# Four changes at the boundaries between the stages of an eight-layer gated decoder kernel

## The diff under test

Four things are moved.

1. The constant rows of `a.kr` are written in 2 x 6 small memsets instead of two large ones, and only after the first normalised sequence is there (`s.xn`).
2. A stage's semaphores are cleared by SyncE within the next stage, at the end or near the end of its program there; the block for the clearing and its barrier are gone, but for the last stage.
3. The expert-choice stage takes its layer-norm statistics in three parts (sequence 0; 1 and 2; 3 to 7), in between the normalisations, instead of in one.
4. GpSimd doesn't wait at the end of the expert stage for its last additions to `x` in DRAM. SyncE waits for them in the top-32 attention, before it loads sequences 4 to 7. The tile `y`, the source of these additions, stays allocated until that stage ends.

```diff
@@ projecting_heads, GpSimd
                 pool.wait_ge(s.const, 1)
-                nc.gpsimd.memset(a.kr[KR:HALF], 1.0).then_inc(s.const, 1)
-                pool.wait_ge(s.const, 2)
-                nc.gpsimd.memset(a.kr[HALF + KR:P], 1.0).then_inc(s.const, 1)
-                pool.wait_ge(s.const, 3)
+                pool.wait_ge(s.xn, 1)
+                for r in range(RING):
+                    for j in range(2):
+                        rows = slice(j * HALF + KR, j * HALF + HALF)
+                        nc.gpsimd.memset(a.kr[rows, r], 1.0).then_inc(s.const, 1)
+                pool.wait_ge(s.const, 1 + 2 * RING)
@@ top_attention, SyncE
                 for n in range(B // 2, B):
+                    sp.wait_ge(g.s_added[n - B // 2], 16 * g.added)
                     sp.dma_start(batch(g.x, n), g.d_x1[n * S:n * S + S, :].rearrange("(t p) d -> p t d", p=P)
                                  ).then_inc(s.x_in, 16)
                 for n in range(1, B):
                     load_ctx(n)
+                clear_ended(sp, g)
@@ choosing, VectorE
-                for t in range(TT):
-                    last = nc.vector.bn_stats(w.stats[:, t, :], g.x[:, t, :])
-                step(last)
-                mean_rstd(nc, step, w)
+                def statistics(lo, hi):
+                    for t in range(lo * NT, hi * NT):
+                        last = nc.vector.bn_stats(w.stats[:, t, :], g.x[:, t, :])
+                    step(last)
+                    mean_rstd(nc, step, part_of(w, lo * NT, hi * NT))
+
+                statistics(0, 1)
                 for j in range(B):
+                    if j == 1:
+                        statistics(1, 3)
+                    if j == 3:
+                        statistics(3, B)
                     if j >= 2:
@@ chosen_experts
+    g.added = NG
...
-        hT, y = sb(tag + "e_hT", [P, 2, F, S]), sb(tag + "e_y", [P, 2, GB, D])
+        hT, y = sb(tag + "e_hT", [P, 2, F, S]), g.y
...
                     add_back(k)
-                for b in range(GB):
-                    pool.wait_ge(g.s_added[b], 16 * NG)
@@ stage, and two new functions
+def stage(nc, g):
+    own = ExitStack()
+    taken = []
+
+    def sem(name):
+        taken.append(own.enter_context(nc.semaphore(name)))
+        return taken[-1]
+    g.ended = g.now
+    g.now = (own, taken)
+    yield sem
+    g.ended[0].close()
+
+
+def clear_ended(sp, g):
+    for one in g.ended[1]:
+        sp.sem_clear(one)
+
+
+def clear_last(nc, g):
+    with nc.Block() as block:
+        @block.sync
+        def _(sp):
+            for one in g.now[1]:
+                sp.sem_clear(one)
+    g.now[0].close()
```

More of the change, by code:

```diff
@@ L559, in _ @@
                 pool.wait_ge(s.const, 1)
-                nc.gpsimd.memset(a.kr[KR:HALF], 1.0).then_inc(s.const, 1)
-                pool.wait_ge(s.const, 2)
-                nc.gpsimd.memset(a.kr[HALF + KR:P], 1.0).then_inc(s.const, 1)
-                pool.wait_ge(s.const, 3)
+                pool.wait_ge(s.xn, 1)
[4 more added lines that the diff above has]
+                pool.wait_ge(s.const, 1 + 2 * RING)
                 if causal:
                     nc.gpsimd.memset(a.mask_q[:], 0.0).then_inc(s.const, 1)
-                    pool.wait_ge(s.const, 4)
+                    pool.wait_ge(s.const, 2 + 2 * RING)
                     nc.gpsimd.memset(a.mask_k[:], 0.0).then_inc(s.const, 1)
-                    pool.wait_ge(s.const, 5)
+                    pool.wait_ge(s.const, 3 + 2 * RING)
                     for h in range(3):
@@ L2975, in build @@
         g.s_added = [sem_kept(f"rows_added{n}") for n in range(4)]
+        g.now = (ExitStack(), [])
         prepare(nc, g, sem_kept)
-        with stage(nc) as sem:
+        with stage(nc, g) as sem:
             channel_attention(nc, g, sem)
@@ L2981, in build @@
             g.rstd2 = l0.enter_context(nc.sbuf_tensor("x2_rstd", [P, B * NT], F32))
-            with stage(nc) as sem:
+            with stage(nc, g) as sem:
                 head_attention(nc, g, sem, "a0", "self", laid_out("a0_"), 0)
-            with stage(nc) as sem:
+            with stage(nc, g) as sem:
                 moe_layer(nc, g, sem, 0)
-        with stage(nc) as sem:
+        with stage(nc, g) as sem:
             head_attention(nc, g, sem, "a1", "causal", laid_out("a1_"), 1)
[L2988 to L2992, removed]
+        with ExitStack() as l1:
+            g.y = l1.enter_context(nc.sbuf_tensor("m1e_y", [P, 2, B // 2, D], F32))
+            with stage(nc, g) as sem:
+                moe_layer(nc, g, sem, 1)
+            with stage(nc, g) as sem:
+                top_attention(nc, g, sem)
+        with stage(nc, g) as sem:
             moe_layer(nc, g, sem, 2)
-        with stage(nc) as sem:
+        with stage(nc, g) as sem:
             head_attention(nc, g, sem, "a3", "biased", laid_out("a3_"), 3)
-        with stage(nc) as sem:
+        with stage(nc, g) as sem:
             moe_layer(nc, g, sem, 3)
+        clear_last(nc, g)
 def kernel(**inputs):
```

## The program it belongs to

```python
x = x + tanh(g_xattn[0]) * channel_attention(layernorm(x), ctx)     # 4 heads over channels
x = x + tanh(g_ffn[0])   * self_attention_and_grouped_moe(layernorm(x))   # 16 heads, 8 experts, top 2, RMS norms
x = x + tanh(g_xattn[1]) * causal_attention(layernorm(x), ctx)      # 16 heads
x = x + tanh(g_ffn[1])   * expert_choice_moe(layernorm(x))          # each of 8 experts takes its 128 best tokens
x = x + tanh(g_xattn[2]) * top32_attention(layernorm(x), ctx)       # keeps the 32 best scores of a row
x = x + tanh(g_ffn[2])   * sparse_moe(layernorm(x))                 # 8 experts, top 2, and a shared one
x = x + tanh(g_xattn[3]) * biased_attention(layernorm(x), ctx)      # 16 heads, with biases
x = x + tanh(g_ffn[3])   * deepseek_moe(layernorm(x))               # 16 experts, top 4

# expert_choice_moe
probs = softmax(einsum('bsd,ed->bse', x, choice_w)); G, I = top_k(swapaxes(probs, -1, -2), 128)
x_in  = x gathered by I;  h = silu(x_in @ w1[e]);  x_mlp = h @ w2[e]
out   = zeros_like(x).at[b_idx, I].add(G[..., None] * x_mlp)
```

## The kernel as it stood

| | us |
|---|---|
| measured time, median of 3 (lowest to highest) | 3784.15 (3778.78 to 3789.24) |
| the profiled execution's own time / its span | 3783.0 / 3781.3 |
| TensorE busy | 3270.7 (86%) |
| VectorE busy | 2248.8 (59%) |
| ScalarE busy | 1496.5 (40%) |
| GpSimd busy | 860.1 (23%) |
| mean granted TensorE clock | 0.924 of full speed |

### One profiled run, no edit

How to read it: one execution, slowest core, us unless ns; L and a number is a source line. 1 busy time by engine, 2 the same in 40 slices (tenths; PEclk the granted TensorE clock), 3 DMA queues, 4 the chain that set the end, 5 groups by cost and what they waited for, 6 DMA issues and landing times. The chain is left out here.

```text
span 3781.3 us, 59884 instructions
## 1 busy us (share of the span) xinstructions
PE 3270.7 (86%) x21158; PEld 2124.3 (56%) x21158; DVE 2248.8 (59%) x5457; ACT 1496.5 (40%) x2151; POOL 860.1 (23%) x1125
## 2 busy tenths in 40 slices
PE   5698999799999868999479889789969999938993
PEld 5542333378888735665446556578844333337882
DVE  5889888533214376776521189753378988655334
ACT  0145777522233235666112123233324777704441
POOL 0100000011123210000056533034320000036636
PEclk9898999899999988999589999889988999959997
DMA  6173343122256244332534310124526222136766
GB/s 223 56 217 101 108 107 101 53 91 90 71 174 224 94 129 129 84 73 53 178 58 93 56 58 18 53 97 147 155 95 173 66 59 65 36 118 201 244 205 191
DMA packets 280828, 429.70 MB, mean 114 GB/s; under 512 B 45862, under 2 KB 204646, under 8 KB 279142
## 3 DMA queue, kind: packets, MB, share of 16 engines
q1 hardware_dynamic: 174934, 246.62, 22.7%
q0 software_dynamic: 38912, 92.32, 8.7%
q10 hardware_dynamic: 66704, 87.05, 6.6%
HBM read 239.08 MB, written 185.60 MB: 112 GB/s over the span
## 5 line engine op out<-in xcount | busy, mean ns | idle before, releaser
L1123 DVE TENSOR_REDUCE a_nm<-a_pR 128x1 f32<-128x512 f32 (+3 forms) x1536 | 869.5, 617 | 98.9 <-PE a_pR L952 50.7
L1074 ACT ACTIVATE a_P<-a_pST 128x1024 f32<-128x1024 f32 (+3 forms) x768 | 693.0, 917 | 329.5 <-PE a_pST L979 205.3
L952 PE MATMUL a_pR<-a_kl,a_ql 64*128 64x512 bf16 (+3 forms) x1536 | 545.3, 371 | 28.1 <-PEq L537 19.9
L973 PE MATMUL a_pST<-a_ql,a_kl 64*128 64x512 bf16 (+3 forms) x1536 | 424.6, 358 | 2.1 <-ACT a_P L1074 1.3
L979 PE MATMUL a_pST<-a_qr,a_kr 35*128 35x512 bf16 (+3 forms) x1536 | 419.0, 354 | 0.0
L952 PEld LDWEIGHTS a_pR<-a_kl,a_ql 64*128 64x128 bf16 x1536 | 144.1, 94 | 432.2 <-DVE a_nm L1123 245.2
L1020 PE MATMUL a_pO<-a_P,a_V 128*17 128x512 f32 (+3 forms) x3072 | 363.3, 545 | 1.4 <-ACT a_P L1074 1.3
L918 POOL CAST a_mm<-a_nm 128x16 bf16<-128x16 f32 x96 | 20.4, 213 | 1349.1 <-issue 942.7
L2648 PE MATMUL m0s_pY<-m0s_W,m0s_hT 128*128 x768 | 177.3, 385 | 0.2 <-issue 0.2
L979 PEld LDWEIGHTS a_pST<-a_qr,a_kr 35*128 35x128 bf16 x1536 | 142.0, 95 | 58.1 <-issue 1.8
L2107 PE MATMUL m3s_pH<-m3s_W,m3s_xTs 128*128 x704 | 172.3, 388 | 1.4 <-issue 1.4
(11 more groups left out here) (543 smaller groups left out, 6698.3 us busy)
## 6 DMA issues: line engine op xcount, KB each, us to landing
a_ql<-a_dq SPq DMA_DIRECT2D x192, 128.0 KB, 3.0
m0s_rows<-expert_rows SPq DMA_DIRECT2D x48, 512.0 KB, 4.2
m3s_rows<-expert_rows SPq DMA_DIRECT2D x88, 256.0 KB, 3.3
expert_y<-m3s_ysb ACTq DMA_DIRECT2D x88, 256.0 KB, 3.8
a_dq<-a_qp SPq DMA_DIRECT2D x72, 256.0 KB, 4.5
a_dk<-a_kp SPq DMA_DIRECT2D x72, 256.0 KB, 2.8
a_kl<-a_dk SPq DMA_DIRECT2D x96, 128.0 KB, 3.3
a_kl<-a_dk SPq DMA_DIRECT2D x192, 64.0 KB, 3.2
```

The costliest lines, as they stand in the source:

```text
L952: last = nc.tensor.matmul(o[:, 0:keys], a.ql[own_rows(j), slot, j // 2, t * P:(t + 1) * P], a.kl[own_rows(j), slot, j // 2, 0:keys], start ...
L973: nc.tensor.matmul(pST[:, pair, j, lo:S], a.kl[own_rows(j), n % RING, pair, kt * P:(kt + 1) * P], a.ql[own_rows(j), n % RING, pair, lo:S], ...
L1074: nc.scalar.activation(Pb[:, k % 2, 2 * pair:2 * pair + 2, lo:S], pST[:, pair, :, lo:S], ACT.Exp, scale=float(DH) ** -0.5).then_inc(s.exp, 1)
L1123: nc.vector.tensor_reduce(nm[:, step % 2, t, j:j + 1], bank(unit)[:, 0:keys], AX.X, ALU.max, negate=True).then_inc(s.used_dve, 1)
```

## Expected

At boundaries nothing overlaps: all engines wait for the next stage's first normalised sequence, so savings there come off the end. 22 (fills) + 27 (boundaries) - 2 (statistics) = 47 us off 3784, about 3738 us, range 3716 to 3764.

## Timing with the edit

Run time went down by 1.1%.

The changed kernel takes 3743.74 us (median of 4 runs, 3741.51 to 3745.77) beside 3782.55 us for the kernel before, timed with it: a ratio of 0.989 with a 95% interval of 0.9877 to 0.9902, 38.8 us less. The forecast was 3738 us, within 3716 to 3764. The profiled execution took 3741.79 us over a span of 3740.1 us, 41.2 us shorter than the span before.

The account below looks back on a forecast made before the run.

Parts of the forecast that it names:

- 47 us forecast: Whole kernel: 22 us from fills plus 27 from boundaries minus 2 for statistics, off 3784 us.
- Fills: Start of each 16-head stage: memsets moved behind the first normalised sequence save 7.5 us for each of three, 22 us.
- no wait for weights: 16-head stage starts: weight loads were expected to be nearly last to arrive, leaving 7.5 us of gain per stage.
- a hold that was not little: 16-head stages: the moved memsets run beside the other sequences' statistics and were expected to hold them up little.
- Boundaries: Eight stage boundaries: clears cost about 36 us, 4 us stay without them, about 5 more are left in; gain 27 us.
- seven boundaries at 17 us: Boundaries other than the one behind the chosen experts: counted to give 17 us of the 27.
- The 10.3 us boundary: Behind the chosen experts: includes the wait for the last additions, which goes too; from 10.3 us to 0.5.
- The 5 us left in at another boundary: Behind the sparse experts: about 5 of 8.5 us is more than clears explain and was expected to stay.
- Statistics: Expert-choice stage: split brings the first sequence some 9 us earlier, the last five wait, TensorE paces; loss of 2 us.

## Afterwards

### Why the prediction was right, and where two of its terms were not

The main cause of the 38.8 us is time at the edges of stages in which nothing else could run: about 22 us from the constant fills of the key ring, which no longer hold up VectorE's first normalisation in the three 16-head attention stages, and about 22 us from boundaries between stages, 35.1 us before and 12.6 after, most of it the clears of semaphores, which had a block and a barrier of their own and now run inside the next stage. The other stages took 3 us more, which leaves 41.2 us between the traces beside 38.8 between the medians. Putting the large fills back at the head of the stages, alone, lengthened those three stages by 22.4 us, and putting the clears back in blocks of their own, alone, made the kernel 19.6 us slower. Of the 47 us forecast the boundaries gave 4.5 less and the untouched stages took 1.9 away.

**Fills, forecast at 22 us: right, in one stage by luck.** The forecast read two tiny VectorE operations of 4.47 and 5.02 us that ended with GpSimd's memset, and took 7.5 us for each stage because the weight loads would then come last. The stages shortened by 7.46, 7.49 and 6.89 us. In the self-attention and the biased stage TensorE's first transposes are indeed released by the last weight load, 1.5 and 2.2 us after their data. In the causal stage they are released by the data (the last of these loads had landed 0.4 us ahead of it), 9.7 us earlier than before, and about 2 us went back because the later fills held up the second sequence: TensorE waited 5.13 us for it instead of 3.05. There two misses, no wait for weights and a hold that was not little, made up the 7.5 us. In the self-attention stage the hold is operations of 0.71 and 0.97 us instead of 0.18. The hold is narrower than the forecast's words: beside twelve small fills at the early place, operations on one tensor and scalars were held, while those on two tensors lasted 0.16 us, so that splitting the fills alone brought 13 of the 22 us. An operation issued right behind held ones still came after them: one lasted 4.33 us behind two such. The Trainium skill, "SBUF — State Buffer", section "Who interferes with whom", says that GpSimd shares a port pair with VectorE's two-port modes, that copies, casts and tensor_scalar operations can enter such a mode, and that whoever comes second waits for the whole instruction. By that rule a held operation ends with the fill, and those that enter no such mode run on; the trace agrees, with 5.02 us for the first kind and 0.16 us for the second.

**Boundaries, forecast at 27 us: the mis-sized term.** The forecast counted seven boundaries at 17 us, and they gave 18.4. The failed step is "The 10.3 us boundary includes the wait for the last additions, which goes too": it took the boundary behind the chosen experts from 10.3 us to 0.5, 9.8 us off, and it went to 6.2, 4.1 us off. With only the clears put back in the changed kernel it took 7.9 us and with only the wait put back 8.6, so the clears were 1.7 us of it and the wait 2.4. The rest is GpSimd: its last addition is issued until 2.25 us after VectorE's last operation, and then it drains for 3.67 us before it joins the barrier, whether or not it has waited for the additions first. That drain is in no row of the views, which leave out instructions that do no work, and the forecast took a row that names the barrier as if the explicit wait were all that stood before it. The 5 us left in at another boundary were about right: behind the sparse experts GpSimd drains until 9.2 us after its last gather, with the clears and without, and 6.2 of 8.5 us stay.

**Statistics, forecast at a loss of 2 us: not shown, and its reason only half right.** The stage grew by 1.25 us between the traces, but with the statistics in one pass again it was 1.9 us longer still. The forecast had TensorE pace this block and only the last five sequences wait. With the split TensorE paced it only from the fourth sequence on: it started 9.75 us earlier, and waited 5.75 us for the second sequence and 3.05 us for the fourth, so that 8.8 us of the start were gone. At the same granted clock, 0.50, the last logits came 56.26 us after the stage's start with the split and 56.79 without, a gain of 0.5 us. The kernel before had them after 54.31 us with one pass, at 0.54, so the growth up to there goes with the clock; why that clock was higher is open.

**What the forecast held fixed.** It took the stages that the change doesn't touch as constant. They are not, from one kernel to the next. Adding the fills' change to the kernel before took off 14.3 us, and removing it from the changed kernel put on 28.6 us, while the three stages themselves moved by 21.8 and 22.4 us. Part of the difference is seen: the grouped experts, untouched, took 594.7 us at a granted clock of 0.94 in the changed kernel and 598.1 at 0.93 with the fills undone, with the same instructions. The sparse experts, untouched too, moved more: 336.3 us at 0.94 with the wait for the last additions put back, and 344.5 at 0.92 with the twelve fills at the early place. Why the granted clock differs is open; so the worth of the fills is known from the sum of their three stages to about 1 us (a single stage, the biased one, moved by 4.9 us in one pair and 8.0 in the other), and from the whole time only to about 7.

### What to carry to other kernels

Constant fills on GpSimd belong where VectorE has no operations on one tensor and scalars to do, or no one waiting for them, and in small pieces if they can't move. Housekeeping between stages, such as clearing semaphores, can run inside the next stage on an engine that has time. When a wait is taken off a boundary, look for what each engine does after it: the drain of an engine that issues indirect DMAs stood behind this one, and the barrier waited for the sum.

### What the runs showed of the hardware

- After indirect DMAs GpSimd needed a time of its own to drain at a block's end, and it was nearly constant in all eight traces: 3.64 to 3.67 us behind the scattered additions of the chosen experts or the wait for them, 9.2 us behind the last gather of the grouped and of the sparse experts, and 2.9 to 3.0 us behind the last gather of the kernel. In blocks that ended with other work its drain lasted 0.03 to 2.5 us. What sets these lengths is open.
- A clear of one semaphore took SyncE 0.057 us (25 of them from 2169.90 to 2171.31), and a boundary without clears and drain costs 0.28 to 0.51 us.
- The same stage of the same instructions differed in TensorE's busy time between kernels that differ only elsewhere, with the granted clock: the 1638 matrix instructions of the sparse experts took 311.1 us at 0.94 and 318.7 at 0.92, the 2632 of the grouped experts 532.6 at 0.94 and 537.2 at 0.93.
- While GpSimd filled constants, VectorE's operations on one tensor and scalars ended with the fill, even on 4 columns (5.02 us instead of 0.17); those on two tensors lasted 0.16 us beside it.
